# ScalarE's DMA queue takes the bulk loads, and TensorE's half blocks stand together by tile

## What was changed

ScalarE now issues the loads of x from the third channel on, those of the later weight bands and edges, and that of the later channels' raw weights; SyncE keeps the first two channels' loads and the copied rows. On TensorE the half blocks of one tile's UP and the next tile's MID and DOWN follow each other, and then the full blocks of MID, DOWN and UP; in the tile in which the next pair of channels' averages are taken, DOWN's half blocks stand behind MID's full blocks instead. The filler matmuls between the layers go from 10 to 17.

```diff
+        def load_piece(queue, k, n):
+            cols = slice(PIECE_ROWS[n] * J_IN, PIECE_ROWS[n + 1] * J_IN)
+            queue.dma_start(xs[k % 3][:, cols], xb[k, :, cols]).then_inc(piece_loaded[k % 3][n], 16)
...
+        def load_w0(queue, dst, k0, k1, loaded):
+            queue.dma_start(dst, w0[k0:k1].partition_broadcast(P)).then_inc(loaded, 16)
...
+        def load_band(queue, k):
+
+            after(queue, wlo_ready, k)
+            queue.dma_start(bandf[:], band[k]).then_inc(band_loaded, 16)
+
+        def load_edge(queue, g):
+            queue.dma_start(edges[g % 2], edge[g]).then_inc(edge_loaded[g % 2], 16)
...
# SyncE
             sp.dma_start(bias_c[:], bias0).then_inc(const_loaded, 16)
-            load_w0(w0_rest, GROUP_CH, NCH, w0_rest_loaded)
-            for n in range(PIECES - LEAD):
-                load_piece(2, n)
...
                 k, t = divmod(ahead, TILES)
                 if ahead < CHUNKS:
                     stack_side(nth(m + LEAD))
-                    if m == 0:
-                        load_piece(2, PIECES - LEAD)
-                        load_band(1)
-                        load_edge(1)
-                    if m == 1:
-                        load_piece(2, PIECES - LEAD + 1)
-                        load_piece(2, PIECES - LEAD + 2)
-                    if m == 2:
-                        load_piece(2, PIECES - 1)
...
-                    if part in (MID, DOWN) and 1 <= ahead <= (NCH - 3) * TILES:
-
-                        load_piece((ahead - 1) // TILES + 3, 2 * ((ahead - 1) % TILES) + part)
-                    if t == 1 and part == UP and 1 <= k < NCH - 1:
-                        load_band(k + 1)
-                    g, first = divmod(ahead, GROUP_CHUNKS)
-                    if first == 0 and part == UP and 1 <= g < NG - 1:
-
-                        load_edge(g + 1)
...
# TensorE
             keep_busy(12)
-            first_full_blocks()
-            half_blocks(FIRST_PRODUCTS[0], False, True).then_inc(part_done, 1)
-            for m in map(nth, range(1, PARTS * CHUNKS)):
-                n, part = divmod(m, PARTS)
-                k, r = n // TILES, m % RING
+            for n in range(CHUNKS):
+                k = n // TILES
                 g, tile = divmod(n, GROUP_CHUNKS)
-
-                if g + 1 < NG and (tile, part) == (GROUP_CHUNKS - 3, UP):
+                mid, down, up = [PARTS * n + part for part in (MID, DOWN, UP)]
+                averages = g + 1 < NG and tile == GROUP_CHUNKS - 2
+
+                if n == 0:
+                    first_full_blocks()
+                    half_blocks(down, False, True).then_inc(part_done, 1)
+                if n >= 2:
+                    pe.wait_ge(*up_rows(n - 2))
+                pe.wait_ge(weights_ready, k + 1)
+                pe.wait_ge(lo_ready, place(mid))
+                half_blocks(mid, True, False)
+                if averages:
+                    average_vars(g + 1)
+                if n > 0 and not averages:
+                    after(pe, down_rows_ready, n - 1)
+                    pe.wait_ge(lo_ready, place(down))
+                    half_blocks(down, True, False)
+                full_blocks(mid, False, True).then_inc(part_done, 1)
+                if averages:
+                    pe.wait_ge(down_rows_ready, n - 1)
+                    pe.wait_ge(mean_ready, g + 2)
+                    pe.wait_ge(var_ready, g + 2)
+                    pe.wait_ge(lo_ready, place(down))
+                    half_blocks(down, True, False)
+                if n > 0:
+                    full_blocks(down, False, True).then_inc(part_done, 1)
+                if g + 1 < NG and tile == GROUP_CHUNKS - 3:
                     pe.wait_ge(down_rows_ready, n)
                     average_means(g + 1)
-                if g + 1 < NG and (tile, part) == (GROUP_CHUNKS - 2, MID):
-                    average_vars(g + 1)
-
-                if part == MID:
-                    if n >= 2:
-                        pe.wait_ge(*up_rows(n - 2))
-                    pe.wait_ge(weights_ready, k + 1)
-                elif part == DOWN:
-                    after(pe, down_rows_ready, n - 1)
-                    if g + 1 < NG and tile == GROUP_CHUNKS - 2:
-                        pe.wait_ge(mean_ready, g + 2)
-                        pe.wait_ge(var_ready, g + 2)
+                pe.wait_ge(half_ready, n + 1)
+                pe.wait_ge(lo_ready, place(up))
+                if n + 1 < CHUNKS:
+                    full_blocks(up, False, False)
+                    half_blocks(up, False, True).then_inc(part_done, 1)
                 else:
-                    pe.wait_ge(half_ready, n + 1)
-                pe.wait_ge(lo_ready, place(m))
-                fresh = part != UP
-                if m % 2 == 0 and m > 0:
-                    full_blocks(m, fresh, False)
-                    mm = half_blocks(m, False, True)
-                elif m + 1 < PARTS * CHUNKS:
-                    half_blocks(m, fresh, False)
-                    mm = full_blocks(m, False, True)
-                else:
-                    half_blocks(m, fresh, False)
-                    full_blocks(m, False, True, (0,)).then_inc(part_done, 1)
-                    mm = full_blocks(m, False, True, (4,))
-                mm.then_inc(part_done, 1)
+                    half_blocks(up, False, False)
+                    full_blocks(up, False, True, (0,)).then_inc(part_done, 1)
+                    full_blocks(up, False, True, (4,)).then_inc(part_done, 1)
...
-            keep_busy(10)
+            keep_busy(17)
...
# ScalarE
+            def load_ahead(m):
+
+                ahead, part = divmod(m + LEAD, PARTS)
+                k, t = divmod(ahead, TILES)
+                if m == 0:
+                    load_piece(act, 2, PIECES - LEAD)
+                    load_band(act, 1)
+                    load_edge(act, 1)
+                if m == 1:
+                    load_piece(act, 2, PIECES - LEAD + 1)
+                    load_piece(act, 2, PIECES - LEAD + 2)
+                if m == 2:
+                    load_piece(act, 2, PIECES - 1)
+                if part in (MID, DOWN) and 1 <= ahead <= (NCH - 3) * TILES:
+
+                    act.wait_ge(lo_ready, PARTS * ahead)
+                    load_piece(act, (ahead - 1) // TILES + 3, 2 * ((ahead - 1) % TILES) + part)
+                if t == 1 and part == UP and 1 <= k < NCH - 1:
+                    load_band(act, k + 1)
+                g, first = divmod(ahead, GROUP_CHUNKS)
+                if first == 0 and part == UP and 1 <= g < NG - 1:
+
+                    load_edge(act, g + 1)
+
...
             act.wait_ge(act_gate_ready, 1)
             act.wait_ge(sums_cleared, 1)
             nc.scalar.activation(act_gate[:], act_gate[:], ACT.Sqrt)
+            act.wait_ge(*piece_of(1, PIECES - 2))
+            load_w0(act, w0_rest, GROUP_CH, NCH, w0_rest_loaded)
+            for n in range(PIECES - LEAD):
+                load_piece(act, 2, n)
             take_root(0)
             centre(0)
             high_part(FIRST_PRODUCTS[0])
@@ -778,6 +790,8 @@
                         if (m + LEAD) % PARTS == MID:
                             centre((m + LEAD) // PARTS)
                         high_part(m + LEAD)
+                    if m <= PARTS * CHUNKS - LEAD:
+                        load_ahead(m - 1)
                     if k + 1 < NCH and m % STEPS == WEIGHT_STEP[(k + 1) % GROUP_CH] + 2:
                         high_weights(k + 1)
                     if part == UP and n >= 1:
```

More of the change, by code:

```diff
@@ L389, in _ @@
             for n in range(PIECES):
-                load_piece(0, n)
-            load_edge(0)
+                load_piece(sp, 0, n)
+            load_edge(sp, 0)
             for n in range(PIECES):
-                load_piece(1, n)
-            load_w0(w0_first, 0, GROUP_CH, w0_first_loaded)
-            load_band(0)
+                load_piece(sp, 1, n)
+            load_w0(sp, w0_first, 0, GROUP_CH, w0_first_loaded)
+            load_band(sp, 0)
             sp.dma_start(ctr[:], centre).then_inc(const_loaded, 16)
             sp.dma_start(bias_c[:], bias0).then_inc(const_loaded, 16)
-            load_w0(w0_rest, GROUP_CH, NCH, w0_rest_loaded)
-            for n in range(PIECES - LEAD):
-                load_piece(2, n)
             LOW, HIGH, WHOLE = (0, EARLY_U // 2), (EARLY_U // 2, EARLY_U), (0, EARLY_U)
```

## What the kernel has to compute

```python
def _gn(v, G=4, eps=1e-5):
    g = v.reshape(B_, G, C_ // G, H_, W_)
    m = jnp.mean(g, axis=(2, 3, 4), keepdims=True)
    s = jnp.var(g, axis=(2, 3, 4), keepdims=True)
    return ((g - m) / jnp.sqrt(s + eps)).reshape(v.shape)
...
# x: 8 x 8 x 1024 x 1024, float32
# layer 0: each channel with its own 13x13 filter, reflected borders
x = x + _L0_conv_ref(_gn(x), L0_conv_w)
# layer 1: 3x3 over all 8 channels, weights of sign times mean, repeated borders
x = x + _L1_conv_ref(_gn(x), L1_conv_weight, L1_conv_bias)
return x
```

## Baseline

| | |
|---|---|
| times of three runs | 592.51, 594.49, 653.15 us (median 594.49) |
| profiled execution, its own time | 591.05 us |
| its span, slowest core (all eight: 582.1 to 589.2) | 589.2 us |
| TensorE busy | 534.7 us (91%) |
| VectorE busy | 482.9 us (82%) |
| ScalarE busy | 424.7 us (72%) |
| DMA queue of SyncE (q1) | 91.75 MB, 53.8% of 16 engines |
| DMA queue of ScalarE (q10) | 66.06 MB, 36.1% of 16 engines |
| granted TensorE clock, mean of the slowest core | 0.990 |

### One profiled run, no edit

One profiled execution on the slowest core, in us unless ns is written; L12 is line 12 of the kernel. 1 busy time (PEld: TensorE's weight loads), 2 busy tenths in 40 slices (PEclk: granted clock), 3 DMA queues, 4 the chain that ended last, 5 costly groups with the idle time before them and its releaser, 6 DMA issues.

```text
span 589.2 us, 8092 instructions; the slowest of 8 cores (582.1 to 589.2 us)
## 1 busy us (share of the span) xinstructions
PE 534.7 (91%) x2954; PEld 240.8 (41%) x2954; DVE 482.9 (82%) x552; ACT 424.7 (72%) x429; POOL 131.9 (22%) x70
## 2 busy tenths in 40 slices
PE   0066999999999999999999999989999999999997
PEld 0022334443444334444334444435555555544453
DVE  3789799678999688997789985389889888787894
ACT  1034788877998869898786867489888867776770
POOL 1414334342444434343442430000000000000000
PEclk9988999999999999999999999989999999999999
DMA  8975989989989989879769799999999999999867
GB/s 229 325 262 129 316 240 299 286 230 275 262 247 272 263 233 278 234 202 248 190 173 303 202 254 254 226 275 248 330 346 343 342 328 347 322 331 337 302 221 245
DMA packets 112445, 158.31 MB, mean 269 GB/s; under 512 B 6687, under 2 KB 85407, under 8 KB 112407
## 3 DMA queue, kind: packets, MB, share of 16 engines
q1 hardware_dynamic: 39474, 91.75, 53.8%
q10 hardware_dynamic: 72933, 66.06, 36.1%
HBM read 74.82 MB, written 67.11 MB: 241 GB/s over the span
## 4 chain that ended last, share of the span: by engine, by line
PE 57%; DMA 28%; SPq 6%; DVE 4%; ACT 2%; issue 2%; ACTq 0%; DVEq 0%
PE acc L521 41%; PE acc L555 11%; DMA x<-y 11%; DMA mixed<-y 5%; PE acc L642 3%; DMA bias_c<-in_bias 3%; DMA halves_y<-y 3%; DMA sides<-halves 3%; SPq L331 2%; DMA mixed<-mixed 2%; SPq L387 2%; DVE x L1056 1%; SPq L373 1%; ACT x L811 1%; ACT halves L799 1%
## 5 line engine op out<-in xcount | busy, mean ns | idle before, releaser
L521 PE MATMUL acc<-halves,both_weights 128*128 128x512 f16 x1140 | 257.5, 381 | 3.1 <-issue 1.8
L642 PE MATMUL acc<-x,sign 128*128 128x512 f16 x584 | 176.5, 384 | 4.7 <-ACT x L825 2.8
L521 PEld LDWEIGHTS acc<-halves,both_weights 128*128 128x128 f16 x1140 | 107.3, 98 | 149.0 <-issue 24.2
L973 DVE SCALAR_TENSOR_TENSOR halves<-x,gain,halves 128x1040 f16<-128x1040 f32 x64 | 93.7, 1466 | 18.9 <-ACT halves L690 18.8
L482 POOL TENSOR_TENSOR mixed<-x 128x1040 f32<-128x1040 f32 x32 | 65.2, 2037 | 145.9 <-DVE halves L973 137.0
L1056 DVE TENSOR_TENSOR x<-halves,x 128x2048 f16<-128x2048 f32 (+2 forms) x39 | 83.9, 2152 | 14.3 <-ACT x L804 14.1
L891 DVE BATCH_NORM_STATS2 xbn<-x 128x6 f32<-128x508 f32 (+1 forms) x128 | 79.1, 668 | 17.2 <-DMA x<-in_xb 17.1
L698 ACT ACTIVATE halves_y<-acc,level,unscale 128x1024 f32<-128x1024 f32 x32 | 38.5, 1204 | 62.2 <-PE acc L521 37.6
L482 POOL TENSOR_TENSOR x<-x 128x1040 f32<-128x1040 f32 x32 | 66.0, 2061 | 71.0 <-DVE halves L973 62.3
L555 PE MATMUL acc<-halves,both_weights 64*128 64x512 f16 x288 | 72.9, 383 | 7.0 <-DMA sides<-halves 5.5
L642 PEld LDWEIGHTS acc<-x,sign 128*128 128x128 f16 x584 | 53.4, 97 | 53.4 <-ACT x L825 4.7
(11 more groups left out here) (112 smaller groups left out, 488.9 us busy)
## 6 DMA issues: line engine op xcount, KB each, us to landing
y<-yst ACTq DMA_DIRECT2D x31, 1024.0 KB, 6.4
x<-in_xb SPq DMA_DIRECT2D x56, 520.0 KB, 5.6
y<-yst ACTq DMA_DIRECT2D x21, 896.0 KB, 10.7
x<-y SPq DMA_DIRECT2D x31, 448.0 KB
sides<-halves SPq DMA_DIRECT2D x96, 130.0 KB, 4.3
y<-spare_out ACTq DMA_DIRECT2D x7, 896.0 KB, 10.6
x<-y SPq DMA_DIRECT2D x22, 256.0 KB, 5.0
y<-both_weights ACTq DMA_DIRECT2D x6, 896.0 KB, 10.4
```

The source lines that it names most:

```text
L521: mm = nc.tensor.matmul(sums(n, part)[:, a:a + 4, :], wt[k % 2][:, w:w + P], part_rows(src[r])[:, a:a + 4, j:j + J_OUT], start=starts and ...
L642: mm = nc.tensor.matmul(out, wt, src[:, c0 + tap - 1:c1 + tap - 1, 1:1 + J_OUT], start=first, stop=last)
L973: nc.vector.scalar_tensor_tensor(out=part_rows(lo[m % RING]), in0=part_source(n, part), scalar=gain[g % 2][:], in1=part_rows(hi[m % RING]) ...
```

## Forecast, written ahead of the run

TensorE was taken to bound the first layer. From 593.5 us, 2.5 us for fewer runs of half blocks and 1.5 us for the start were taken off, the second layer unchanged: 589.5 us, range 582 to 597.

## On the chip

Change in run time: +0.82%.

The changed kernel took 597.98 us (median of 20 runs; 594.62 to 603.5) against 593.3 us for the kernel before on the same chips: a ratio of 1.0082, 95% interval 1.0063 to 1.0102. It is slower by 4 to 6 us; 589.5 us was forecast. The profiled execution took 600.55 us, one of the longer ones, and that of before, 591.05 us, was one of the shorter, so the two traces lie further apart than the medians, and their differences must not be added up to the result.

What follows compares the result with a forecast made beforehand.

Steps and rivals of the forecast that it cites:

- The half blocks: TensorE, first layer: 36 runs of half blocks instead of 48, 12 x 0.2 = 2.5 us less, all on the path.
- The start: First half block's 4.3 us wait for copied rows: the copy lands earlier on its own queue, 2.5 us gained at most.
- the constants: At the start, loads on ScalarE's queue share the DMA engines with the small constants: 1 us taken off the gain.
- ScalarE's issues: ScalarE, first layer: load issues mostly hidden; its waits for MID's sums, nearly 2 us a tile, cover two loads a tile.
- The way to "slower": ScalarE's issues not hidden or blocked: MID's sums 1 us late in 20 tiles, late stores, about 612 us; chance 0.09.

## Looking back

### Why the prediction was wrong

**Main cause.** The changed kernel came out 0.8% slower because its new order of matmuls needs copied rows sooner than they land: the rows that a DMA copies to partitions 64 to 127 for the half blocks, above all those of DOWN, the second of a tile's three products MID, DOWN and UP. Taken alone, with the queues as before, it made the kernel 8.4 us slower (601.07 us, ratio 1.0142, 1.0103 to 1.0180); with the copied rows and the waits for them left out, the same order took 587.91 us against 588.11 us for the old order. So what it costs, net, came with the copies: TensorE's waits for them rose from 4.2 to 9.4 us with the order alone and to 7.6 us in the changed kernel (means of the eight cores; 12.9 on the changed kernel's slowest core). With the whole change and no copied rows the kernel took 586.21 us.

The prediction counted matmuls and changes of mode: twelve runs of half blocks fewer, 2.5 us less, "all of it on the path". It never asked what putting DOWN's half blocks ahead of MID's full blocks does to DOWN's producers. That is the step that failed: it took the order as if it only removed time from a path on which nothing waited, and put the wait for copied rows behind the start at nothing. Nothing waited there because the old order left some 13 us or more from the end of UP to DOWN's half blocks two tiles on; the new one leaves some 10.6 us for ScalarE's copy-out of UP's sums (1.19 us), a high half (1.06), VectorE's low half (1.31) and a DMA of 5 to 7 us. In one tile of the changed kernel this stretch took 11.4 us, with a copy of 7.14 us in it, and TensorE waited 0.79 us. VectorE's other work can hold up the low half too: the longest wait, 4.20 us on the slowest core, stood behind the mixing of the next weights and a copy of 7.21 us.

**The half blocks: price right, yield lost.** Twelve runs of 64-row matmuls fewer at 0.2 us each were to save 2.5 us. Where nothing waited, a tile fell from 10.09 to 9.98 us; half a run less per tile, so 0.22 us a run. The Trainium skill, "TensorEngine Tiling (Array Packing)", section "Key Properties", says that changing the tiling mode drains TensorE; these 0.22 us for going to 64 rows and back fit that. But the prediction set nothing against this gain, and three times TensorE now stops 1.34 instead of 0.58 us for the next channel's weights: MID's half blocks, the first to use them, stand right behind UP's, and VectorE finishes them no sooner. With the three stops for the averages of the next pair of channels that is 6.0 us instead of 3.3. With the copied rows left out, gain and loss cancel: 588.11 us in the old order and 587.91 in the new.

**The start: no gain.** The prediction let the first copied rows land earlier with a queue to themselves, 2.5 us at most, minus a microsecond for the constants: 1.5 us. With the queues alone changed the kernel took 593.65 us against 592.9 (0.9996 to 1.0041), and the three tiles behind the first took 31.7 us against 31.1. The wait of 4.3 us that it started from was the longest of the eight cores in one execution; their waits up to 56 us averaged 3.0 us, and 2.9 us with the queues alone changed. The copies' median landing time rose from 4.4 us to 5.6 us in the changed kernel (slowest cores), and to 5.4 to 6.3 us with the queues alone (all cores): a queue of its own takes a copy out from behind the bulk loads of its queue, and leaves it beside them on the same DMA engines, which were busy 93% of the time from 75 to 160 us and 89% from 160 to 245 us before (slowest core). The Trainium skill, "DMA: Bandwidth & Descriptors", section "Issuing engines are not separate DMA queues", says that transfers run on the same 16 engines and interleave, whichever engine starts them; this trace agrees, with the 5.6 us after against 4.4 before. Where the order has made the copies urgent, the queue does help: the three tiles behind the first took 36.3 us with the order alone and 32.8 us with both parts, and the kernel 601.07 and 597.98 us.

**ScalarE's issues: right.** They were to be hidden; the queues alone cost nothing measurable (593.65 us against 592.9). The way to "slower" that the prediction named, MID's sums late by ScalarE's issues, with late stores, at 612 us, did not come: TensorE waited 1.3 us for MID's sums before and after. It came out slower by another way that was not named.

**What was tried on the cause.** In the changed kernel, letting ScalarE and VectorE make the next half before they copy out UP's sums takes UP out of DOWN's way; it took 594.16 us, a ratio to before of 1.0030 against 1.0082, some 3 us less. Behind 80 us the waits for copies fell from 2.6 to 1.1 us (means of the cores), but the stops for the averages went too, 2.0 us; how the 3 us divide was not tried. What remains (1.0006 to 1.0055) fits the stops for the weights and the first tiles, but was not taken apart.

**Open.** In the profiled executions the second layer was 3 to 4 us longer in the changed kernel, but also with either part of it alone, and the queues alone as a whole cost nothing measurable; whether that is more than the spread of single executions was not tried. The runs without copied rows leave out 96 transfers of 130 KB as well as the waits for them; how much of the gain is the freer DMA engines was not separated.

### What to carry to other kernels

An engine that is always busy shows no wait, and that says nothing of how close its inputs come. Before moving a consumer forward, walk the loop from the last event its operands depend on, through each in-order engine and DMA, and set it against the time the new order leaves, with the late landings (here 7 to 10 us) and not the median. A queue of its own gives an urgent transfer only part of the time back while the same DMA engines are full (here 601.07 to 597.98 us); the other way is to let its producers run sooner (here on to 594.16 us, other stops included).

### What the runs showed of the hardware

A wait can cost TensorE more than its length. With the new order alone (core 0), TensorE waited 1.66 us at 67 us, ran one product's half blocks, and waited 3.26 us more; the clock granted from 72.8 to 77.5 us was 0.56 of full speed, near the lower of its two levels (1.2 GHz of 2.4), against 1.00 from 59 to 66 us (columns: stretch, length, busy us and counts of PE, PEld, DVE, ACT and POOL, granted clock, DMA share, GB/s):

```profile
59.00:66.00 7.00, 7.00 (x34) 3.12 (x32) 4.71 (x6) 5.31 (x6) 2.65 (x2) 1.00 0.99 289
...
72.80:77.50 4.70, 4.66 (x15) 1.56 (x16) 4.23 (x7) 0.00 (x0) 2.02 (x1) 0.56 1.07 318
77.50:82.00 4.50, 4.50 (x22) 2.05 (x21) 1.34 (x2) 3.62 (x4) 0.00 (x0) 1.00 0.42 124
```

The three half blocks behind the wait start 0.38 to 0.43 us apart instead of 0.22, and the 36 full matmuls took 9.32 instead of 8.00 us, so the second wait cost nearly 2 us on top of its 3.26. Behind the first, of 1.66 us, the half blocks started 0.22 us apart as ever.
